# A GRU with two FFNs and a modulated mix: parts of two mixes moved within the last FFN, a gelu as first activation, the norm sums in two slots of block 1, and the last high part made by ScalarE

**Profiler page.** One profiled execution on the slowest core, in us unless ns is written; L12 is line 12 of the kernel. 1 busy time (PEld: TensorE's weight loads), 2 busy tenths in 40 slices (PEclk: granted clock), 3 DMA queues, 4 the chain that ended last, 5 costly groups with the idle time before them and its releaser, 6 DMA issues.

```text
span 1492.7 us, 57819 instructions
## 1 busy us (share of the span) xinstructions
PE 1380.2 (92%) x23222; PEld 1109.3 (74%) x23222; DVE 962.2 (64%) x5267; ACT 753.9 (51%) x3472; POOL 262.1 (18%) x669
## 2 busy tenths in 40 slices
PE   7889999999999999999999999999999997999998
PEld 6777777777777777777777777777777775776775
DVE  5667777776666666666766666666666666445445
ACT  4655555554555545454555444444555555445444
POOL 2111111111111111111111111111111111133233
PEclk9999999999999999999999999999999999999999
DMA  8100000000000000000000000000000001010100
GB/s 260 40 3 13 14 13 13 13 13 13 13 14 13 13 13 13 13 13 13 14 14 13 14 14 13 13 13 13 6 13 10 13 10 51 22 57 10 48 29 29
DMA packets 27159, 34.94 MB, mean 23 GB/s; under 512 B 3331, under 2 KB 22538, under 8 KB 26506
## 3 DMA queue, kind: packets, MB, share of 16 engines
q1 hardware_dynamic: 26738, 31.23, 6.8%
q10 hardware_dynamic: 152, 0.01, 0.0%
HBM read 22.80 MB, written 8.40 MB: 21 GB/s over the span
## 4 chain that ended last, share of the span: by engine, by line
PE 68%; ACT 15%; DVE 12%; issue 4%; POOL 1%; POOLq 0%; DVEq 0%; DMA 0%
PE bank L508 62%; DVE rh_hi L1596 5%; ACT tr L1145 4%; DVE h L1625 2%; PE bank L979 2%; PE bank L589 2%; ACT cand_keep L1154 2%; ACT half_ring L1156 2%; PE bank L622 1%; ACT hp_hi L1159 1%; DVE h L1627 1%; DVE yo L1573 1%; ACT q2T L1067 1%; ACT hp_half L1162 1%; ACT u_t L1058 1%
## 5 line engine op out<-in xcount | busy, mean ns | idle before, releaser
L508 PEld LDWEIGHTS bank<-h,wpart 128*128 128x128 f16 x7104 | 263.7, 105 | 113.2 <-DVE h L1625 107.2
L508 PE MATMUL bank<-h,wpart 128*128 128x8 f16 x7104 | 326.0, 169 | 8.3 <-DVE h L1625 7.0
L508 PE MATMUL bank<-x_blk,wx 128*128 128x128 f32 (+2 forms) x792 | 277.6, 458 | 0.3 <-DVE bpart L1283 0.3
L508 PE MATMUL bank<-rh_hi,wpart 128*128 128x8 f16 x4064 | 190.6, 170 | 81.4 <-DVE rh_hi L1596 81.4
L508 PEld LDWEIGHTS bank<-rh_hi,wpart 128*128 128x128 f16 x4064 | 147.6, 105 | 138.5 <-DVE rh_hi L1596 134.1
L508 PE MATMUL bank<-h_lo,wpart 128*128 128x8 f16 x3552 | 230.5, 171 | 0.1
L1156 ACT ACTIVATE half_ring<-h 128x16 f32<-128x16 f32 x512 | 111.3, 217 | 212.9 <-DVE h L1627 212.9
L1154 ACT ACTIVATE cand_keep<-bank 128x16 f32<-128x16 f32 x512 | 95.2, 186 | 216.0 <-PE bank L508 215.4
L508 PEld LDWEIGHTS bank<-x_blk,wx 128*128 128x128 f32 x792 | 199.6, 314 | 0.4 <-DVE bpart L1283 0.4
L1625 DVE TENSOR_TENSOR_SCAN h<-zero_z,cand_keep 128x32 f16<-128x32 f32 x508 | 113.8, 224 | 111.7 <-ACT cand_keep L1154 92.6
L508 PEld LDWEIGHTS bank<-h_lo,wpart 128*128 128x128 f16 x3552 | 164.1, 106 | 4.2
(11 more groups left out here) (236 smaller groups left out, 2435.3 us busy)
## 6 DMA issues: line engine op xcount, KB each, us to landing
x_blk<-in_xB SPq DMA_DIRECT2D x32, 128.0 KB, 2.2
xt<-in_xrows SPq DMA_DIRECT2D x32, 128.0 KB, 2.1
mixed<-xo SPq DMA_DIRECT2D x32, 128.0 KB, 1.7
out<-result SPq DMA_DIRECT2D x7, 512.0 KB, 3.0
x<-mixed SPq DMA_DIRECT2D x12, 256.0 KB, 4.1
wh<-in_Wh SPq DMA_DIRECT2D x4, 256.0 KB, 3.5
x<-in_w1P SPq DMA_DIRECT2D x1, 1024.0 KB, 7.4
x<-in_w2P SPq DMA_DIRECT2D x1, 1024.0 KB, 9.3
```

The costliest lines, as they stand in the source:

```text
L508: return pe.matmul(o, l, r, start=start, stop=True, skip_group_check=True)
```

**Timings so far.**

| | before |
|---|---|
| median of 3 runs | 1493.58 us (1493.2 to 1495.97) |
| the profiled execution's own time | 1494.59 us |
| its span | 1492.7 us |
| PE busy | 1380.2 us, 92% |
| DVE busy | 962.2 us, 64% |
| ACT busy | 753.9 us, 51% |
| POOL busy | 262.1 us, 18% |
| chain that ended last | PE 68%, ACT 15%, DVE 12%, issue 4%, POOL 1% |

**Task.**

```python
# x: (8, 512, 256), cond: (8, 256); GRU with hidden 256 over 512 steps
def step(h, inp):
    x_t, prop = inp
    comb = concatenate([x_t, h]); z = sigmoid(comb @ Wz + bz); r = sigmoid(comb @ Wr + br)
    h_cand = tanh(concatenate([x_t, r * h]) @ Wh + bh)
    h_new = (1.0 - z) * h + z * h_cand
    return where(prop, tanh(h_new @ Wp + bp), h_new), h_new      # prop: every 4th step
def bitlinear(x, w, b):                                          # int8 activations, ternary weights
    return einsum('bsi,oi->bso', activation_quant(rmsnorm(x)), weight_quant(w)) + b
x = x + bitlinear(gelu(bitlinear(gru(x, cond), w1, b1)), w2, b2) # 256 -> 1024 -> 256
# modulated mix over tokens
w = weight / 16 * y[:, None, :]
w = w * rsqrt(sum(w * w, axis=2, keepdims=True) + 1e-08)
m = einsum('boi,bil->bol', w, x.reshape(b, in_f, img_size)).reshape(b, img_size, out_f)
h = m                                                            # low-rank FFN, 3 blocks
for blk in range(3):
    y = qlora_linear(h, q[2 * blk], ...)
    y = gelu(layernorm(y, gamma[blk], beta[blk]))
    h = qlora_linear(y, q[2 * blk + 1], ...) + h
x = x + h
```

**Modification.** It moves the first half of batch 0's mix ahead of the transposes of the last FFN. It puts a gelu of one column at the head of ScalarE's program. The norm sums leave the last four steps of block 0 (bank F[0]) for slots 2 and 6 of block 1, two matmuls each, in the hidden-gate bank of the next block; the sums are read in slot 7, and the input product that starts that bank anew waits for it. GpSimd makes their power after the first statistics, not before. Of the last batch, ScalarE makes the last high part of the gelu output, and VectorE the low part after it.

```diff
@@ gpsimd
-            pool.wait_ge(cn_add, 1)
-            pool.tensor_tensor(cinv[:, :], cnorm[:, :], neg_half[:, :], ALU.pow).then_inc(cn_pow, 1)
...
                 stats(n, 0, D)
+                if n == 0:
+                    pool.wait_ge(cn_add, 1)
+                    pool.tensor_tensor(cinv[:, :], cnorm[:, :], neg_half[:, :], ALU.pow).then_inc(cn_pow, 1)
                 stats(n, 1, H)
@@ tensor
-            def cond_norm(i):
-                m, k = i // 2, i % 2
-                if i == 0:
+            def cond_norm(m, bank):
+                if m == 0:
                     pe.wait_ge(cn_in, 1)
-                l = mm(F[0][:, m * B:(m + 1) * B], csq[:, k, m * P:(m + 1) * P], ysq[:, k, :], start=(i == 0))
-                if i == 3:
+                for k in range(K2):
+                    l = mm(bank[:, m * B:(m + 1) * B], csq[:, k, m * P:(m + 1) * P], ysq[:, k, :],
+                           start=(m == 0 and k == 0))
+                if m == 1:
                     l.then_inc(cn_ps, 1)
...
-                elif s >= 12:
-                    cond_norm(s - 12)
...
+                    if n == 0 and with_ffn and slot in (2, 6):
+                        cond_norm(int(slot == 6), setH[1 - b])
...
+                        if i == 4 and n == 0 and with_ffn:
+                            pe.wait_ge(cn_add, 1)
...
             for slot in range(4):
                 ffn_end(NBLK - 2, slot)
+            mix_part(0, 0)
             for slot in range(1, BLK):
...
                 if slot == 8:
-                    mix_part(0, 0)
                     mix_part(1, 0)
...
-                        if w == WH:
-                            pe.wait_ge(ghi_ok[a], n + 1 + k)
+                        if w == WH and k == 0:
+                            pe.wait_ge(ghi_ok[a], n + 1)
+                        elif w == WH:
+                            pe.wait_ge(g_ok[a], n + 3)
@@ scalar
+            act.wait_ge(con, 2)
+            act.activation(t1[:, 0:1], ones32[:, 0:1], ACT.Gelu)
             act.wait_ge(scale_ok, 1)
...
+            def last_high():
+                act.wait_ge(g_ok[1], 2 * 3 * (B // 2))
+                act.activation(g16[0][:, 1, 1, :], g[:, 1, 1, :], ACT.Copy, scale=bscale[:, 5:6]).then_inc(g_ok[1], 1)
...
                     gelus(1, pr, blk)
+            last_high()
@@ vector
-                elif (s, pos) == (16, 0):
+                elif (s, pos) == (23, 0):
                     dve.wait_ge(cn_ps, 1)
-                    dve.tensor_scalar(cnorm[:, :], F[0][:, 0:K2 * B], 1e-8, None, ALU.add).then_inc(cn_add, 1)
+                    dve.tensor_scalar(cnorm[:, :], setH[0][:, 0:K2 * B], 1e-8, None, ALU.add).then_inc(cn_add, 1)
...
-                    dve.wait_ge(g_ok[a], n)
-                    dve.tensor_scalar(g16[0][:, a, m, :], ...).then_inc(ghi_ok[a], 1)
-                    dve.wait_ge(ghi_ok[a], n)
+                    if n == 2 * 3 * (B // 2) and a == 1:
+                        dve.wait_ge(g_ok[a], n + 1)
+                    else:
+                        dve.wait_ge(g_ok[a], n)
+                        dve.tensor_scalar(g16[0][:, a, m, :], ...).then_inc(ghi_ok[a], 1)
+                        dve.wait_ge(ghi_ok[a], n)
```

More of the change, by code:

```diff
@@ L1734, in split_g @@
                     n = 2 * (3 * pr + blk) + m + 1
-                    dve.wait_ge(g_ok[a], n)
-                    dve.tensor_scalar(g16[0][:, a, m, :], g[:, a, m, :], bscale[:, 3 + blk:4 + blk], None,
-                                      ALU.mult).then_inc(ghi_ok[a], 1)
-                    dve.wait_ge(ghi_ok[a], n)
+                    if n == 2 * 3 * (B // 2) and a == 1:
+                        dve.wait_ge(g_ok[a], n + 1)
+                    else:
+                        dve.wait_ge(g_ok[a], n)
+                        dve.tensor_scalar(g16[0][:, a, m, :], g[:, a, m, :], bscale[:, 3 + blk:4 + blk], None,
+                                          ALU.mult).then_inc(ghi_ok[a], 1)
+                        dve.wait_ge(ghi_ok[a], n)
                     dve.scalar_tensor_tensor(g16[1][:, a, m, :], g[:, a, m, :], bscale[:, 3 + blk:4 + blk],
```

**Predicted.** The prediction took three places of the change to lie on the path that sets the end: 1.3 + 1.0 + 0 + 0 = 2.3 us off 1493.58, giving 1491.3 us, range 1489.9 to 1492.9 us.

**After the run.** The kernel needs nearly the same time, 0.22% less.

The changed kernel takes 1491.23 us (median of 15 runs, 1490.58 to 1492.98); the kernel before, run beside it, takes 1494.94 us (15 runs). The ratio is 0.9978, 95% interval 0.997 to 0.9986: faster by 0.22%, some 3.3 us (the medians lie 3.7 us apart), and not surely by more than 0.2%. The profiled spans are 1492.7 and 1489.5 us.

A forecast was written before the change was run, and what follows sets the result against it.

The forecast's parts named there:

- The last FFN: TensorE's queue at the end: a quarter of the early mixes (2.13 us) moves into a 1.79 us gap; 1.3 us off.
- The table load: Block 1's recurrence step before the first gelu: a 1.28 us load, about 0.25 us to spare; 1.0 us off.
- The norm sums: GRU blocks 0 and 1: 1.0 and 0.35 us off, against 0.3, 0.65 and 0.4 added in slots 2, 6, 7; even.
- The fear that GpSimd's first power is slow: Block 1's statistics: first power costs 1.8 us; with slots 6 and 7 costing 1.5 us more than counted, 1494.6 us.
- ScalarE's high part at the end: Last linear layer: twelve matmuls take 2.76 us back to back, so an earlier operand gives nothing; 0 us.

**Why the prediction was right on the side and the time, and wrong on the largest term.**

The main cause of the measured outcome is TensorE's level in the last FFN. In the kernel before TensorE ended the GRU at 1.2 GHz and stood idle 1.79 us ahead of the last FFN's first transposes, and the eight matmuls of the first layer and the first seven of the early mixes still ran at 1.2 GHz (the mix 427 ns apart, later 216). With 8 matmuls of the mix moved into that gap TensorE rises to 2.4 GHz while it works there, 2.2 us after the GRU's last transposes and not 9.6, and keeps it. The stretch from the last transposes of the GRU to those of the second activation fell from 15.02 to 12.85 us, 2.17 us of the 3.2 us between the two profiles. With the move alone taken back it took 15.18 us, and the timed kernel lost some 2.1 us of its gain.

That the gain comes with the level, and not with the shorter queue alone, was shown by giving TensorE the same 8 matmuls in the gap as extra work and moving nothing: the stretch took 13.14 us. In four profiles with the gap empty and all 32 matmuls of the mix behind it, the level rose 7.9 to 9.9 us after the GRU's last transposes and the stretch took 14.17 to 15.18 us; in the two with the gap filled it rose after 2.2 and 2.5 us. So the filled gap is worth 1.0 to 2.0 us, and how much of it one execution shows depends on when the level would have risen otherwise. With the 8 matmuls left out altogether, so that the gap was empty and the queue short, the stretch was 13.74 us, in one profile in which the level rose last of all, after 10.5 us; that this is longer than with them is not shown beyond that profile. On the two levels the Trainium skill, "TensorE: Matmul & The Clock Gate", Part 1, says that an idle array goes at 1.2 GHz and a busy one at 2.4 GHz. The spacing of 427 and 216 ns in this trace agrees with the two levels; but at the end of the GRU, where the profile still counts TensorE as 76% busy (14.90 of the last 19.7 us), the spacing is that of the lower one (213 ns where it is 109 ns later).

- **The last FFN, 1.3 us forecast, 2.17 measured.** The mechanism given was work taken out of a queue that ends last, 2.13 us of it, less 0.3 us for transposes that start late and less 0.4 us of waiting for the tokens (which leaves 1.4; 1.3 was taken). This is the step that failed: it had no change of TensorE's level in it, and the filled gap that brings this change is worth 1.0 to 2.0 us. The price of 0.267 us a matmul was the mean of a group of 32 that mixed two speeds, 427 and 216 ns. In the gap, at the level that stood there, the moved matmuls would have taken 3.4 us by an estimate from the 427 ns, some 1.4 us more than there was room for; they took 2.13 us because the level rose under them. Behind the gap, at 216 ns, the moved quarter is worth 1.73 us. The wait for the tokens was seen but was 1.30 us and not 0.4, because the matmuls ahead of it ran faster while the tokens landed 3.5 us after their issue as before. So beside a filled gap the shorter queue gave 0.29 us; with the gap empty it was 1.28 us, close to the forecast. The transposes were not late at all: they start 3.75 us after those of the GRU, before 3.76.
- **The table load, 1.0 us forecast.** With the gelu at the head of ScalarE's program alone, slots 6 and 7 of block 1 took 5.18 us where they took 6.20, 1.02 us off; right. The load of 1.28 us stood in a step that had about 0.25 us to spare. Beside the norm sums, whose wait falls into the same two steps, the gelu gives only 0.70 us (6.77 against 6.07). The Trainium skill, "ScalarE: Activation LUTs", section "What ACT_TABLE_LOAD costs", has 1283 ns for the load and 1380 ns of drain besides, 2.66 us for a switch. The trace has the same 1283 ns but no drain: the load starts 17 ns after the end of ScalarE's instruction before it, and the next starts 1.30 us after the load's start.
- **The norm sums, even forecast, 0.3 us off measured.** The terms: 0.94 us off in block 0 (forecast 1.0), 0.37 off in slot 3 (0.35), 0.1 added in slot 2 (0.3), 0.56 in slot 6 (0.65), 0.34 in slot 7 (0.4). All costs were set a little high, slot 2 most. The gain in slot 3 is not surely the change's: with only the gap in the last FFN filled, and the sums in their old place, slot 3 was as short. The fear that GpSimd's first power is slow because it is the first did not come true: the first power of the statistics took 0.58 us, and the one of 16 columns 2.94 us, before 2.92.
- **ScalarE's high part at the end, nothing forecast.** From the first of the twelve matmuls of the last linear layer to VectorE's result it is 2.59 us in both; right.
- **The sum.** 2.3 us were forecast and some 3.3 measured, so the last FFN's error went through to the sum. The time itself, 1491.3 us against 1491.23, is close by an accident: the kernel before was 1493.58 us in the three runs that the forecast started from and 1494.94 us in the fifteen beside the changed one. The chances leaned to a change within 0.2% (0.71); it came out at 0.22%, interval 0.14 to 0.30%, just over that line.

What stays open: in the GRU's 447 steps from block 4 on, profiles differ by up to 2.3 us in sum with no step off by over 0.1 us (1078.3 us in the changed kernel, 1080.2 us with the move undone, 1077.9 us with the quarter left out). The instructions there are the same, and no run was made to explain it; the single parts are no larger than this scatter, and none of them shows in the timed runs. Open too is why the level rises when it does: where the gap is empty, the moment varies by up to 2.6 us between profiles.

**What to carry to other kernels.**

Before a group of matmuls is priced by its mean, look at the spacing of their starts: seven at 427 ns and 25 at 216 give a mean that fits neither what is moved nor what stays. Where TensorE waits between two short chains, any matmuls in the gap can be worth more than the work they carry, since what follows them runs at the higher level; here 8 matmuls of pure extra work took 1.0 to 2.0 us off the stretch. The moment at which the level rises is not the same in every execution, so one profile of each kernel does not give the size: the same code took 14.17 to 15.18 us. And a faster engine meets its transfers earlier: 1.30 us of the gain turned into a wait for tokens that land when they land.

**What the runs showed of the hardware that was not expected.**

- TensorE's level was low at the end of the GRU, although the profile counts it 76% busy there (14.90 us of 1240 to 1259.7): the second layer's matmuls of 256 columns are 213 ns apart (six in 1.49 us). It rose while eight mix matmuls ran right behind them; where a gap of 1.79 us stood there instead, the eight matmuls of the first layer all ran at the lower level.
- An idle time of 1.30 us did not lower it: in the changed kernel TensorE waited that long for tokens, and the first start after it was 320 ns before the next, all others 216.
- The moment of the rise varies: with the gap empty 7 matmuls of the mix went at 427 ns before, 8 with the move undone, 5 with the norm sums alone, 3 with the gelu alone and 9 with the quarter left out.
- The granted clock of the profile's page was 1.00 at both levels; the record behind it begins with the rise, 1269.37 us into the kernel before.
- One table load of 1.28 us at the head of the program served both tanh and gelu; the kernel before has two loads.
